# Work moved between the engines of a gated attention and Hadamard feed-forward kernel, and new orders on all of them

## The edit

It gives pieces of work to other engines by the tables, writes the sign copies of the Hadamard matrix as four wide operations, makes DVE's `cross` two operations for four, splits Hadamard products 6 and 7 (over four blocks each) into a high and a low half that TensorE can run apart, and reorders the calls of every engine. The number of matmuls and of transferred bytes stays.

```diff
-CTX_SCALED_BY = ("act", "pool", "act", "pool")
-CTX_RESTORED_BY = ("act", "pool", "pool", "pool")
+CTX_SCALED_BY = ("act", "pool", "pool", "act")
+CTX_RESTORED_BY = ("pool", "pool", "pool", "pool")
 OUTPUT_BY = ("pool", "pool")
-LAST_BIT_BY = ("dve", "dve", "pool", "pool")
-Y_KEPT_BY = ("dve", "act", "act", "act")
+LAST_BIT_BY = ("dve", "dve", "pool", "pool", "pool", "pool", "pool", "dve")
+Y_KEPT_BY = ("dve", "dve", "act", "act")
 CROSSED_BY = ("pool", "dve", "dve")
-Z_ROUNDED_BY = ("act", "act", "act", "act", "act", "act", "act", "act")
-Z_TURNED_KEPT_BY = ("act", "act", "act", "act", "dve", "act", "act", "act")
-
-
-SUMMED_BY = (("vector", "scalar", "scalar", "scalar", "vector"),
+Z_ROUNDED_BY = ("act", "act", "act", "act", "dve", "dve", "act", "act")
+Z_TURNED_KEPT_BY = ("act", "act", "act", "act", "act", "dve", "act", "act")
+
+
+SUMMED_BY = (("scalar", "scalar", "vector", "scalar", "scalar"),
              ("scalar", "scalar", "scalar", "vector", "scalar"),
-             ("scalar", "scalar", "scalar", "vector", "scalar"))
-ROUNDED_BY = (("scalar", "gpsimd", "gpsimd", "gpsimd"),
-              ("gpsimd", "gpsimd", "vector", "scalar", "scalar", "scalar", "vector", "vector"),
-              ("gpsimd", "scalar", "scalar", "scalar"))
+             ("scalar", "scalar", "scalar", "scalar", "scalar"))
+ROUNDED_BY = (("gpsimd", "gpsimd", "gpsimd", "vector"),
+              ("gpsimd", "scalar", "gpsimd", "vector", "scalar", "gpsimd", "scalar", "gpsimd"),
+              ("scalar", "gpsimd", "scalar", "gpsimd"))
...
-            def signed(first, last):
-
+            def signed(first, last, step):
+
+                own = had_w[:, first:last:step, :]
                 pool.wait_ge(had_loaded, 16)
-                for i in range(first, last):
-                    made = pool.tensor_scalar(had_w[:, i, :], had[:, :], float(SIGNS[i]), 0.0, ALU.mult, ALU.add)
-                if last == len(SIGNS):
-                    made.then_inc(had_made, 1)
+                pool.tensor_scalar(own, had[:, :].unsqueeze(1).to_broadcast([P, own.shape[1], P]), float(SIGNS[first]), 0.0,
+                                   ALU.mult, ALU.add).then_inc(had_made, 1)
...
-                pool.wait_ge(pair_done, s + 1)
                 for a in range(2):
+                    pool.wait_ge(pair_done, s + a)
                     for b, op in enumerate((ALU.add, ALU.subtract)):
                         pool.tensor_tensor(after[:, a, b, :], before[:, a, 0, :], before[:, a, 1, :], op).then_inc(cross_done, 1)
...
-                pool.tensor_scalar(rounded_to(n), z[:, t, own], sq2[:, t:t + 1], ROUND, ALU.mult, ALU.add).then_inc(zr_pool, 1)
+                if t < T - 1:
+                    pool.tensor_scalar(rounded_to(n), z[:, t, own], sq2[:, t:t + 1], ROUND, ALU.mult, ALU.add).then_inc(zr_pool, 1)
+                else:
+                    pool.tensor_scalar(rounded_z(n), z[:, t, own], sq2[:, t:t + 1], 0.0, ALU.mult, ALU.add).then_inc(zr_pool, 1)
...
             first_rsqrt(0)
+            first_rsqrt(1)
+            x_diagonal(0)
+            x_diagonal(1)
+            signed(4, 6, 1)
+            signed(6, 10, 2)
             ctx_scaled(1)
-            x_diagonal(0)
-            first_rsqrt(1)
-            signed(0, 5)
-            ctx_scaled(3)
+            ctx_scaled(2)
+            signed(0, 4, 1)
+            ctx_dequantised(0)
+            signed(7, 10, 2)
             ctx_dequantised(1)
-            x_diagonal(1)
             ctx_dequantised(2)
             ctx_dequantised(3)
-            signed(5, 10)
-            w_round(0, 1)
             first_output(0)
             second_rsqrt(0)
+            w_round(0, 0)
+            w_round(0, 1)
+            second_rsqrt(1)
             w_round(0, 2)
-            second_rsqrt(1)
-            w_round(0, 3)
-            w_clamp(0, 3)
+            w_clamp(0, 0)
             w_clamp(0, 2)
             w_round(1, 0)
-            w_round(1, 1)
-            w_clamp(1, 7)
+            w_round(1, 2)
+            w_round(1, 5)
+            w_round(1, 7)
+            first_output(1)
             cross(1)
             last_bit(0, 1)
             last_bit(0, 3)
+            w_round(2, 1)
+            w_round(2, 3)
+            w_clamp(2, 0)
             w_clamp(2, 1)
-            w_round(2, 0)
-            first_output(1)
-            w_clamp(2, 2)
             w_clamp(2, 3)
+            last_bit(1, 0)
+            last_bit(1, 2)
+            last_bit(1, 1)
...
                 dve.wait_ge(pair_done, s + 1)
-                for a in range(2):
-                    for b, op in enumerate((ALU.add, ALU.subtract)):
-                        dve.tensor_tensor(after[:, a, b, :], before[:, a, 0, :], before[:, a, 1, :], op).then_inc(cross_done, 1)
+                for b, op in enumerate((ALU.add, ALU.subtract)):
+                    dve.tensor_tensor(after[:, :, b, :], before[:, :, 0, :], before[:, :, 1, :], op).then_inc(cross_done, 2)
...
             times_up(7)
             low_part(6)
             pair(5, 0)
+            second_scale(0)
+            low_part(7)
             pair(5, 1)
-            low_part(7)
             cross(5)
-            w_clamp(2, 0)
             pair(7, 0)
             pair(7, 1)
-            last_bit(1, 0)
+            w_clamp(2, 2)
             maximum_half(0)
             maximum_half(1)
             second_scale(1)
-            last_bit(1, 2)
+            round_z(4)
             z_codes(4)
-            last_bit(1, 1)
             z_codes(6)
-            keep_zqT(4)
+            round_z(5)
+            z_codes(5)
             last_bit(1, 3)
-            z_codes(5)
+            final_scale(0)
+            keep_zqT(5)
+            z_codes(7)
             final_half(0, 0)
+            final_scale(1)
             final_half(0, 1)
-            final_scale(1)
-            z_codes(7)
             final_half(1, 0)
             final_half(1, 1)
...
             def transform(s):
 
-
                 pe.wait_ge(lo_done, s + 1)
                 if s == 0:
                     pe.wait_ge(xqT_done, T)
                 y_free("had", s)
-                if s < NARROW:
-                    for i in range(4):
-                        last = split_product(y_bank("had", s)[:, 256 * (i // 2):256 * (i // 2 + 1)], s % AHEAD, i, i % 2 == 0, i % 2 == 1,
-                                             WINDOW[i % 2], 2)
-                else:
-                    for i in range(4):
-                        last = split_product(y_bank("had", s)[:, :], s % AHEAD, i, i == 0, i == 3, WINDOW[i], 4)
+                for i in range(4):
+                    last = split_product(y_bank("had", s)[:, 256 * (i // 2):256 * (i // 2 + 1)], s % AHEAD, i, i % 2 == 0, i % 2 == 1,
+                                         WINDOW[i % 2], 2)
+                last.then_inc(y_done, 1)
+
+            def transform_high(s):
+
+                pe.wait_ge(hi_done, s + 1)
+                y_free("had", s)
+                for i in range(4):
+                    pe.matmul(y_bank("had", s)[:, :], hi[:, s % AHEAD, P * i:P * (i + 1)], had_w[:, WINDOW[i]:WINDOW[i] + 4, :],
+                              start=(i == 0), stop=False)
+
+            def transform_low(s):
+
+                pe.wait_ge(lo_done, s + 1)
+                for i in range(4):
+                    last = pe.matmul(y_bank("had", s)[:, :], lo[:, s % AHEAD, P * i:P * (i + 1)], had_w[:, WINDOW[i]:WINDOW[i] + 4, :],
+                                     start=False, stop=(i == 3))
                 last.then_inc(y_done, 1)
...
-            gate(7)
             up(6)
-            transpose_a(5)
+            up(7)
             transform(4)
             transpose_a(6)
-            up(7)
             transform(5)
+            transform_high(6)
+            transpose_a(7)
+            transform_low(6)
+            transform_high(7)
+            transform_low(7)
             transpose_z(3)
-            transpose_a(7)
-            transform(6)
-            transform(7)
             transpose_z(2)
             transpose_z(1)
-            transpose_z(0)
             down(0, 0)
             down(0, 1)
+            transpose_z(0)
             down(0, 2)
             down(0, 3)
             transpose_z(4)
             transpose_z(6)
+            transpose_z(5)
             down(1, 0)
             down(2, 0)
-            transpose_z(5)
             down(2, 1)
+            down(2, 2)
+            transpose_z(7)
             down(1, 1)
-            transpose_z(7)
             down(1, 2)
-            down(2, 2)
             down(1, 3)
             down(2, 3)
```

More of the change, by code:

```diff
@@ L250, in part_wait @@
             crossed = min(n, 2) if t else n
-            engine.wait_ge(cross_done, 2 * GROUPS * t + 2 * crossed)
+            engine.wait_ge(cross_done, 2 * GROUPS * t + 4 * ((crossed + 1) // 2))
             if n > crossed:
@@ L255, in last_bits_wait @@
         def last_bits_wait(engine, t, n):
-            before = sum(b == "dve" for b in LAST_BIT_BY) if t else 0
-            by = LAST_BIT_BY[:n] if t == 0 else ("dve",) * n
```

(160 more changed lines are left out.)

20 lines of the change are left out of this document (11 added, 9 removed).

## What the kernel has to compute

```python
def xattn(x, weight):            # blocks of 128 along K (x) and 128x128 (weight), to e4m3 and back
    return einsum('emk,enk->emn', quant_dequant_act_1x128(x), quant_dequant_weight_128x128(weight))

def act_quant(x):
    scale = 127.0 / clip(max(abs(x), axis=-1), 1e-5)
    return clip(round(x * scale), -128, 127) / scale
def weight_quant(w):
    scale = clip(mean(abs(w)), 1e-5)
    return clip(round(w / scale), -1, 1) * scale
def h_bitlinear(x, w):           # fwht: normalised Walsh-Hadamard transform of the last axis
    return einsum('bsh,oh->bso', act_quant(fwht(x)), weight_quant(w))
def ffn(x, w_gate, w_up, w_down):     # 512 -> 2048 -> 512
    return h_bitlinear(silu(h_bitlinear(x, w_gate)) * h_bitlinear(x, w_up), w_down)

x = x + tanh(g_xattn) * xattn(layernorm(x), ctx)        # x, ctx: (4, 512, 512) float32
x = x + tanh(g_ffn) * ffn(layernorm(x), w_gate, w_up, w_down)
```

## The kernel as it stood

| quantity | value |
|---|---|
| time, median of 2 runs | 87.17 us (87.13 to 87.2) |
| the profiled execution's own time | 87.42 us |
| its span, slowest core (all: 84.6 to 85.6) | 85.6 us |
| busy: PE / DVE / ACT / POOL | 62.0 / 68.8 / 70.2 / 47.0 us |
| chain that ended last: PE / DVE / POOL / issue / ACT | 24 / 19 / 16 / 14 / 14% |
| HBM read; last weights in at about | 14.29 MB; 46 us |

### Profiler output for the unedited kernel

One profiled execution on the slowest core, in us unless ns is written; L12 is line 12 of the kernel. 1 busy time (PEld: TensorE's weight loads), 2 busy tenths in 40 slices (PEclk: granted clock), 3 DMA queues, 4 the chain that ended last, 5 costly groups with the idle time before them and its releaser, 6 DMA issues.

```text
span 85.6 us, 1205 instructions; the slowest of 8 cores (84.6 to 85.6 us)
## 1 busy us (share of the span) xinstructions
PE 62.0 (72%) x334; PEld 40.9 (48%) x334; DVE 68.8 (80%) x156; ACT 70.2 (82%) x115; POOL 47.0 (55%) x70
## 2 busy tenths in 40 slices
PE   0000245099989979979989998999777996997930
PEld 0000034099445445765334695854636875536820
DVE  1034799997996887899999999999999998789340
ACT  1587479999993999997996899997999999969500
POOL 4002039999996999999903205808999717000000
PEclk9999999999999999999999999999999999999999
DMA  0989999999999999999995000000000000000312
GB/s 0 260 213 220 355 298 333 321 360 360 329 302 348 348 337 367 321 341 356 333 356 230 4 0 0 0 0 0 0 8 0 0 0 0 0 4 0 123 59 71
DMA packets 3465, 14.89 MB, mean 174 GB/s; under 512 B 386, under 2 KB 1154, under 8 KB 1922
## 3 DMA queue, kind: packets, MB, share of 16 engines
q1 hardware_dynamic: 3312, 14.75, 53.1%
q10 hardware_dynamic: 146, 0.07, 0.3%
HBM read 14.29 MB, written 0.52 MB: 173 GB/s over the span
## 4 chain that ended last, share of the span: by engine, by line
PE 24%; DVE 19%; POOL 16%; issue 14%; ACT 14%; DMA 6%; SPq 1%; DVEq 0%; POOLq 0%
PE bank L1258 8%; DMA ctx_sb<-own_dram 6%; PE bank L1202 6%; POOL ctx_sb L368 5%; ACT ternary L463 4%; ACT ternary L468 4%; POOL ternary L352 4%; POOL ctx_sb L360 4%; DVE cols L982 3%; ACT raw L580 2%; DVE lo L860 2%; POOL had_w L376 2%; PE bank L1160 2%; PE bank L1124 2%; PE bank L1161 2%
## 5 line engine op out<-in xcount | busy, mean ns | idle before, releaser
L463 ACT ACTIVATE ternary<-raw 128x2048 bf16<-128x2048 f32 (+1 forms) x11 | 18.4, 1674 | 0.0
L1202 PE MATMUL bank<-ternary,xqT 128*128 128x512 bf16 x64 | 15.5, 379 | 0.4 <-DVE ternary L794 0.4
L387 POOL TENSOR_SCALAR ternary<-ternary 128x2048 bf16<-128x2048 int16 (+1 forms) x6 | 10.7, 1791 | 6.2 <-DVE ternary L789 3.8
L468 ACT ACTIVATE ternary<-raw,cols 128x2048 int16<-128x2048 f32 (+1 forms) x7 | 11.5, 1637 | 1.8 <-DVE cols L781 1.8
L382 POOL TENSOR_SCALAR ternary<-raw,cols 128x2048 int16<-128x2048 f32 (+1 forms) x6 | 10.5, 1758 | 0.7 <-DVE cols L781 0.7
L1160 PE MATMUL bank<-had_w,hi 128*128 128x256 f32 (+1 forms) x32 | 9.6, 329 | 1.7 <-DVE lo L860 1.7
L1202 PEld LDWEIGHTS bank<-ternary,xqT 128*128 128x128 bf16 x64 | 5.9, 100 | 6.9 <-issue 1.0
L1161 PE MATMUL bank<-had_w,lo 128*128 128x256 f32 (+1 forms) x32 | 9.0, 310 | 0.0
L1105 PE MATMUL bank<-ident,cam 128*128 128x128 f32 x2 | 0.9, 462 | 10.7 <-DVE cam L696 10.7
L1153 PE MATMUL bank<-ctx_sb,stage 128*128 128x512 f32 x16 | 8.4, 651 | 0.3 <-POOL ctx_sb L368 0.3
L1160 PEld LDWEIGHTS bank<-had_w,hi 128*128 128x128 f32 x32 | 6.1, 189 | 3.4 <-DVE lo L860 3.0
(11 more groups left out here) (122 smaller groups left out, 160.4 us busy)
## 6 DMA issues: line engine op xcount, KB each, us to landing
raw<-w_gate_dram SPq DMA_DIRECT2D x4, 1024.0 KB, 13.9
raw<-w_up_dram SPq DMA_DIRECT2D x4, 1024.0 KB, 24.0
raw<-w_down_dram SPq DMA_DIRECT2D x4, 1024.0 KB, 32.4
ctx_sb<-own_dram SPq DMA_DIRECT2D x4, 256.0 KB, 6.9
x_sb<-own_dram SPq DMA_DIRECT2D x2, 256.0 KB, 3.9
out_dram<-x_sb SPq DMA_DIRECT2D x4, 128.0 KB, 2.2
ident<-identity_dram ACTq DMA_DIRECT2D x1, 64.0 KB, 3.6
had<-hadamard_dram SPq DMA_DIRECT2D x1, 64.0 KB, 7.2
```

What stands on the lines that cost most here:

```text
L387: pool.tensor_scalar(piece(ternary, m, i), piece(quotient, m, i), 1.0, -1.0, ALU.min, ALU.max).then_inc(ternary_done[m][i], 1)
L463: act.activation(share(ternary, m, i), share(raw, m, i), ACT.Abs, accum_out=wpart[:, SHARES * m + i:SHARES * m + i + 1]).then_inc(summed[" ...
L468: act.activation(piece(quotient, m, i), piece(raw, m, i), ACT.Copy, scale=winv[:, m:m + 1]).then_inc(rounded["scalar"][m], 1)
L1202: last = pe.matmul(dst[:, :], xqT[:, k, P * t:P * (t + 1)], ternary[:, m, at:at + D], start=(k == 0), stop=(k == KB - 1))
```

## Timing with the edit

Run time went up by 13.4%.

| | before | after |
|---|---|---|
| median | 87.34 us (10 runs, 86.87 to 88.49) | 99.16 us (11 runs, 98.2 to 100.12) |
| ratio | 1 | 1.1336, 95% interval 1.1294 to 1.1378 |
| span of the profiled slowest core | 85.6 us | 97.5 us |
| busy PE / DVE / ACT / POOL | 62.0 / 68.8 / 70.2 / 47.0 us | 69.8 / 77.5 / 65.6 / 56.6 us |

A forecast was written before the change was run, and what follows sets the result against it. No single engine was taken to bound the middle, the vector engine coming nearest, with a GpSimd chain ahead of the attention. The sum was 87.2 - 0.7 - 0.8 - 0.4 = 85.3 us, range 83.2 to 87.5.

The forecast's parts named there:

- Work taken off DVE and ACT was to shorten the path: From 50 to 60 us: DVE busy 9.64 of 10 us, ACT 9.46, GpSimd 4.70; relieving the first two shortens the path.
- DVE was to be busy 2.0 us less: Whole kernel: DVE loses two absolute sums and three butterflies (4.5 us), gains a copy, two roundings, a clamp (about 2.5 us).
- The attention was to end 0.7 us earlier: GpSimd chain from 12.04 to 25.6 us: wide sign copies and earlier diagonals outweigh one added context block; gain about 0.7 us.
- Between 40 and 72 us, 0.8 us were to be gained: Path from 40 to 72 us: only 0.8 us of the moved work counts, since DVE still does nearly everything there.
- The end was to gain 0.4 us: Kernel end: split Hadamard products and code block 4's rounding kept on DVE, against slower GpSimd butterflies; 0.4 us gained.
- splitting the last two Hadamard products: Kernel end: lets the high half start before the low part is ready; part of the 0.4 us gain, not sized separately.
- the 1.73 allowed: Kernel end: a last butterfly on GpSimd was to take 1.73 us against 0.69, three in a row.
- the strongest way to a slower kernel: Second half: butterflies queue behind five GpSimd weight operations, last transposes wait; two 1 us waits and a lost gain give 88.0 us.
- forecast 5: ACT: loses two wide roundings, a dequantised block, a copy, two roundings of z, gains two half sums; 5 us less.
- forecast 9: GpSimd over the whole kernel: gains about 9 us of work, partly where it was idle.

## Review

### Why the prediction was wrong

The main cause of the 11.8 us: DVE (the vector engine) and GpSimd hold each other up when both work on SBUF, and the change made GpSimd busy for 9.6 us more, all of it with work on SBUF, beside DVE operations that the end waits for. Three numbers show it. The old kernel with six GpSimd clamps that nobody reads added in its idle time took 94.3 us instead of 87.0. The new kernel with GpSimd's weight work exchanged for one-column powers, which keep it about as long with next to no SBUF work, took 91.6 us (5.2% over the old kernel instead of 13.4%), and DVE was busy 67.0 us in it instead of 77.5. And in the old kernel so filled, DVE's maxima ended 0.55 and 0.54 us after the GpSimd operation beside them, having lasted 2.20 and 2.14 us instead of 0.69 and 0.75.

The Trainium skill, SBUF — State Buffer, section "Who interferes with whom", says that a DVE instruction in a two-port mode contends with GpSimd, and so does one with two SBUF inputs when the GpSimd instruction reads SBUF; that whichever is first holds the shared ports for its whole instruction while the other is blocked and not merely slowed; and that `tensor_reduce` is free of it. The traces agree with that rule: single clamps, roundings and butterflies of DVE took up to 2.37, 2.65 and 2.37 us instead of 0.69, 1.28 and 0.69, operations with an operand in PSUM stayed at 0.68 us and the reduction of 128x2048 at 2.28 us.

- **Work taken off DVE and ACT was to shorten the path, as GpSimd had room and only had to deliver in time.** This is the step that failed. GpSimd's time was taken as free where it was idle. DVE was to be busy 2.0 us less and was busy 8.7 us more (77.5 us): the operations moved away saved about what was forecast (1.8 us, read from the kernel with the powers), and those that stayed grew. On the path the excess is 4.4 us ahead of the gate products (a rounding 2.65 us instead of 1.28, two clamps 4.29 instead of 1.29, the second figures from the kernel with the powers) and 4.8 us in the tail (two butterflies 3.53 us instead of 1.29, a clamp 1.45 instead of 0.68, two maxima 3.27 instead of 1.44). Of the latter, 3.6 us show between the first Hadamard product and the last scale: on all eight cores at least 29.9 us instead of 26.4, and 26.4 again with the powers.
- **The attention was to end 0.7 us earlier.** It ended 1.8 us later. GpSimd's chain of context work was done at 25.2 us, against 25.6, though four of its small operations took 3.25 us, held by DVE, instead of 1.39. The loss was on TensorE. The warm-up matmuls no longer stood directly ahead of the first attention product: TensorE had gaps of 0.5 and 0.9 us there, and the products followed each other at 0.85 us until 26.8 us, then at 0.43 us. In the old kernel products that stood together were already 0.43 us apart at 22.4 us. With tile 1's products put between those of tile 0, tile 0 was complete at 29.2 us. By itself this was not what set the time: with the old order of the attention and the first weight's scale made early, the kernel still took 97.53 us (12.1% over).
- **Between 40 and 72 us, 0.8 us were to be gained.** The first gate product was 4.0 us late and the first Hadamard product 7.6 us late. Behind the wait for the clamps TensorE ran at a granted clock of 0.50 (1.2 GHz) from 45 to 50 us, where it had 1.00 before; in the tail the same from 82 to 88 us. TensorE had been busy 1.08 us of the 5 from 40 to 45 us. Two idle stretches, each made by waits for late DVE work, so cost a second time. What a fall costs shows in the kernel with the powers, where four cores kept 1.00 and four fell to 0.50 once in either stretch (a mean of 0.83 from 40 to 50 us; the new kernel had 0.69). From the gate products to the Hadamard products those four needed about 0.9 us more (12.3 to 12.5 against 11.3 to 11.6), and behind the last scale 1.1 us more (9.2 against 8.1). The Trainium skill, TensorE: Matmul & The Clock Gate, section "What's actually happening", describes the half rate as the default that activity releases; the traces agree, since in the kernel with the powers, the early scale and the old attention order, where TensorE was busy 9.8 of the 10 us from 40 to 50 us and no longer waited for the clamps, the clock stayed at 1.00 there on all eight cores.
- **The end was to gain 0.4 us.** From the first Hadamard product on, 4.4 us were lost. Part of the 0.4 us was to come from splitting the last two Hadamard products, so that their high half need not wait for the low part. There was no such wait to save: in the old kernel TensorE waited 1.7 us in all for a low part, in three products that the change does not split, while the last two ran without a gap from 66.89 us on. The last butterflies on GpSimd took 1.54 us, less than the 1.73 allowed, and did not queue behind GpSimd's weight work, which had been named as the strongest way to a slower kernel: GpSimd waited 1.3 us for DVE there. The price was paid by DVE beside them.
- **What was right:** the work moved. ACT lost 4.6 us (forecast 5), GpSimd gained 9.6 (forecast 9, but part of the 9.6 is time in which DVE held it), and one wide sign copy of four windows took 0.62 us in place of four at 0.35.

Where it was lost: with all assignments and orders up to the gate products put back, the kernel took 90.4 us, 3.7% over; so 9.6 of the 13.4 points came from the front. The timelines also put the larger part there: 7.6 of the 12.0 us by which DVE's last operation was late were lost ahead of the first Hadamard product. The attempt to put the third weight and the tail back alone gave 100.16 us, as the mixed orders made new waits; the tail is priced only by the 3.7% that the kernel with the old front still lost. What stays open in part is how the 5.2% that the powers leave divides between new orders and waits for GpSimd. With the old attention order and the early scale added it was 3.7%, within the intervals; in the traces the first Hadamard product then came at 49.3 to 49.6 us on all cores, instead of 50.8 to 52.1 (old kernel: 47.5 to 48.7). The chain that ended last then ran over 9 us through GpSimd's stand-ins for five pieces of the third weight, which take 1.2 us longer than the real pieces.

### What to carry to other kernels

Before moving work to GpSimd, list the DVE operations that will run beside it: those from SBUF to SBUF with two tensor inputs, and casts, roundings and clamps, can be held until GpSimd's whole instruction is over, so a 0.7 us operation may take 2.2. GpSimd's own operations can be held by them in turn. By these runs, idle time of GpSimd is free only beside DVE work that reads PSUM or reduces, or where the DVE operation is not waited for. A cheap test is to add GpSimd operations that nobody reads to the kernel as it stands, and see what it costs.

### What the runs showed of the hardware that was not expected

- Beside long GpSimd operations it is DVE that loses most: GpSimd's clamp of 128x2048 took 1.89 us alone and 2.06 to 2.35 beside DVE, while DVE's clamp went from 0.69 to over 2 us. But GpSimd is held too: in after a rounding of 128x2048 took 2.94 us instead of 1.97 beside DVE's rounding, and three context operations of 128x128 took 0.80 to 1.31 us instead of 0.37, beside DVE operations with two SBUF inputs that took 0.68 to 0.74.
- The custom maximum over two SBUF tensors (0.69 us) is held in the same way as a plain `tensor_tensor`: 2.20 us beside a GpSimd clamp, where a butterfly of 0.69 us took 2.37.
- A cast on DVE is held as well: with the powers in place of the weight work, one cast of 128x512 from int16 to bf16 took 1.24 us instead of 0.29, beside GpSimd's last butterflies. It ended at 80.2 us, they at 80.05.
- In the attention of after, matmuls took twice their time until 26.8 us although the granted clock in the profile's rows is 1.00 there; only their spacing (0.85 us, then 0.43 us) shows it.
